# Attention of a transformer kernel: queries and keys as float32r halves in two row tiles, with another split of PSUM

### What does this kernel compute?

```python
qkv = (x @ w_qkv.T).reshape(B, N, 3, H, D).transpose(2, 0, 3, 1, 4)
q, k, v = (qkv[0], qkv[1], qkv[2])
N_c = context.shape[1]
kv = context.reshape(B, N_c, 2, H, D).transpose(2, 0, 3, 1, 4)
extra_k, extra_v = (kv[0], kv[1])
k = jnp.concatenate([extra_k, k], axis=2)
v = jnp.concatenate([extra_v, v], axis=2)
attn = jnp.einsum('bhnd,bhmd->bhnm', q * scale, k).astype(jnp.float32)
attn = jax.nn.softmax(attn, axis=-1).astype(dtype)
out = jnp.einsum('bhnm,bhmd->bhnd', attn, v)
out = out.transpose(0, 2, 1, 3).reshape(B, N, C)
return out @ w_proj.T + b_proj
```

### Which lines change?

Queries and keys become two float32r halves each, and three products of halves are stacked: 3 x 16 = 48 rows, with two more rows for the negated maxima. Heads go in pairs: one head of a pair lies on partitions 0 to 49, the other on 64 to 113, so that each matmul of scores or maxima has a half-height tile. One copy of the keys serves scores and maxima, in two buffers that alternate by head group. PSUM becomes three single banks for scores, one for the weighed values and a ring of two double banks for the maxima; a step has four 512-wide exponentials and two maxima reduced 1024 wide (two heads at once). The loops are written out. The core of the diff:

```diff
-SLOTS = 6
-K_RUNS = ((0, 3), (0, 2), (0, 1))
-Q_RUNS = ((0, 3), (1, 2), (2, 1))
-K_LOADS, Q_LOADS = len(K_RUNS), SLOTS
-SR = SLOTS * D
+HALF = P // 2
+PAIRS = G // 2
+K_RUNS = ((0, 2), (0, 1))
+Q_RUNS = ((0, 1), (0, 2))
+K_LOADS, Q_LOADS = 2 * len(K_RUNS), 2 * len(Q_RUNS)
+SR = 3 * D
+MR = 2
+KCOLS = KEYS + KEYS % 2
 E, RK, FF = 8, 64, 1024
 NF = FF // P
 NP = E // 2
 R8 = 8
 LN_EPS = 1e-5
 PR = 3
+SB = 3
...
-    qd = nc.dram_tensor("q_parts", (3 * D, HEADS, T), BF16)
-    kd = nc.dram_tensor("k_parts", (3 * D, HEADS, KPAD), BF16)
+    qd = nc.dram_tensor("q_parts", (2 * D, HEADS, T), F32)
+    kd = nc.dram_tensor("k_parts", (2 * D, HEADS, KPAD), F32)
...
-        sc_ps = [ctx.enter_context(nc.psum_tensor(f"sc_ps{i}", [P, 2, 512], F32)) for i in range(2)]
+        sc_ps = [ctx.enter_context(nc.psum_tensor(f"sc_ps{i}", [P, 512], F32)) for i in range(SB)]
         pv_ps = ctx.enter_context(nc.psum_tensor("pv_ps", [P, 512], F32))
-        mx_ps = [ctx.enter_context(nc.psum_tensor(f"mx_ps{i}", [P, 512], F32)) for i in range(3)]
-        tr_ps = mx_ps[2]
-        out_bank = [sc_ps[0][:, 0, :], sc_ps[0][:, 1, :], sc_ps[1][:, 0, :], sc_ps[1][:, 1, :]]
-        tr_bank = [pv_ps[:, :], mx_ps[0][:, :], mx_ps[1][:, :], tr_ps[:, :]]
+        mx_ps = [ctx.enter_context(nc.psum_tensor(f"mx_ps{i}", [P, 2, 512], F32)) for i in range(2)]
...
-        KX = sb("KX", [P, G, KEYS], BF16, att)
+        KB1 = sb("KB1", [P, PAIRS, KCOLS], F32, att)
...
-        KM = sb("KM", [P, G, KEYS], BF16, att)
-        QS = [sb(f"QS{i}", [P, G, QB], BF16, att) for i in range(NQ)]
+        QS2, QS3 = (sb(n, [P, PAIRS, QB], F32, att) for n in ("QS2", "QS3"))
+        sb("to_CP", [P, 3584 - 2 * PAIRS * QB], F32, att)
+        KB0 = sb("KB0", [P, PAIRS, KCOLS], F32, att)
+        QS0, QS1 = (sb(n, [P, PAIRS, QB], F32, att) for n in ("QS0", "QS1"))
+        QS = [QS0, QS1, QS2, QS3]
+        KB = [KB0, KB1]
...
+        WIDE = KEYS // CH
+        SPANS = [(c, t, j) for c in [*range(T // CH, WIDE), *range(T // CH)] for t in range(4) for j in range(PAIRS)]
+        for j in range(PAIRS):
+            SPANS.insert(16 + 16 * j, (WIDE, None, j))
+        OPS = len(SPANS)
+        assert OPS == 2 * KT
         LEAD = 4
 
-        def m_ops(kt):
-
-            at = range(M_OPS * (kt + LEAD) // KT, M_OPS * (kt + 1 + LEAD) // KT)
-            return [(1 + n // M_OPS, n % M_OPS) for n in at]
+        def m_op(i, kt, k):
+
+            n = 2 * (kt + LEAD) + k
+            return i + 1 + n // OPS, n % OPS
...
+            def load_q(i):
+                g, qb = divmod(i, NQ)
+                for s in range(2):
+                    heads = slice(g * G + s, g * G + G, 2)
+                    at = HALF * s
+                    for part, n in Q_RUNS:
+                        sp.dma_start(QS[qb][at:at + n * D, :, :], qd[D * part:D * (part + n), heads, qb * QB:(qb + 1) * QB]).then_inc(q_in[qb], 16)
+                        at += n * D
+
+            def load_k(g, c):
+                cols = slice(c * CH, min(c * CH + CH, KCOLS))
+                for s in range(2):
+                    heads = slice(g * G + s, g * G + G, 2)
+                    at = HALF * s
+                    for part, n in K_RUNS:
+                        sp.dma_start(KB[g % 2][at:at + n * D, :, cols], kd[D * part:D * (part + n), heads, cols]).then_inc(km_in[c], 16)
+                        at += n * D
+
+            def load_m(i):
+                sp.wait_ge(mrow_ready, i + 1)
+                for s in range(2):
+                    rows_s = mrow[s * MR * PAIRS:(s + 1) * MR * PAIRS, :]
+                    sp.dma_start(QS[i % NQ][HALF * s + SR:HALF * s + SR + MR, :, :], rows_s).then_inc(m_in, 16)
...
+            for i in range(BLOCKS):
+                g, qb = divmod(i, NQ)
+                sp.wait_ge(qk_mm, i * G * KT + 1)
+                if i + 2 < BLOCKS:
+                    load_q(i + 2)
+                if i == 0:
+                    sp.wait_ge(ones_ready, 4)
+                if qb == 0 and g + 1 < NG:
+                    for c in [*range(T // CH, NCH), *range(T // CH)]:
+                        load_k(g + 1, c)
+                if i + 1 < BLOCKS:
+                    load_m(i + 1)
...
-                    act.activation(PB[:, 0, :, bass.ds(t * P, P)], out_bank[w].rearrange("p (k t) -> p k t", k=4), ACT.Copy).then_inc(c_p0, 1)
-                if at := tile(i, u, 0):
-                    t, w = at
-                    act.wait_ge(c_r1, t + 1)
-                    act.activation(PB[:, 1, :, bass.ds(t * P, P)], rest[w][:, :].rearrange("p (k t) -> p k t", k=4), ACT.Copy).then_inc(c_p1, 1)
+                    act.activation(PB[:, 0, :, t * P:(t + 1) * P].bitcast(F32R), out_bank[w].rearrange("p (k t) -> p k t", k=4), ACT.Copy).then_inc(c_p0, 1)
...
+            keep_turned(0)
+            for i in range(BLOCKS):
+                for kt in range(KT):
+                    r = rows(kt)
+                    if kt == TURN + 1 and i + 1 < BLOCKS:
+                        keep_turned(i + 1)
+                    for h in range(G):
+                        n = (i * KT + kt) * G + h
+                        if h == 0 and px_free(kt, i) > 0:
+                            act.wait_ge(pv_mm, px_free(kt, i))
+                        act.wait_ge(qk_mm, n + 1)
+                        act.activation(PX[(KT * i + kt) % PR][0:r, h, :], sc_ps[n % SB][0:r, :], ACT.Exp,
+                                       scale=D ** -0.5).then_inc(exp_done, 1)
+                    if kt == 0 and i:
+                        evacuate(i - 1)
+            evacuate(BLOCKS - 1)
...
-                    v.tensor_tensor(out=rest[w][:, :].rearrange("p (k t) -> p k t", k=4),
-                                    in0=out_bank[w].rearrange("p (k t) -> p k t", k=4), in1=PB[:, 0, :, bass.ds(t * P, P)],
-                                    op=ALU.subtract).then_inc(c_r1, 1)
-                    link(v.tensor_copy(V[:, t, :], tr_bank[w][:, C:2 * C]))
-                    v.wait_ge(c_p1, t + 1)
-                    v.tensor_tensor(out=PB[:, 2, :, bass.ds(t * P, P)], in0=rest[w][:, :].rearrange("p (k t) -> p k t", k=4),
-                                    in1=PB[:, 1, :, bass.ds(t * P, P)], op=ALU.subtract).then_inc(c_p2, 1)
+                    v.tensor_copy(V[:, t, :], tr_bank[w][:, C:2 * C]).then_inc(c_v, 1)
+                    v.tensor_tensor(out=PB[:, 1, :, t * P:(t + 1) * P].bitcast(F32R),
+                                    in0=out_bank[w].rearrange("p (k t) -> p k t", k=4), in1=PB[:, 0, :, t * P:(t + 1) * P],
+                                    op=ALU.subtract).then_inc(c_p1, 1)
...
-            def maxima(g, qb, kt, part=slice(0, None)):
-
-                for k, (ahead, n) in list(enumerate(m_ops(kt)))[part]:
-                    if isinstance(g, int) and not 0 <= g * NQ + qb + ahead < NG * NQ:
-                        continue
-                    c, q = M_ORDER[n]
-                    v.wait_ge(mx_mm, (g * NQ + qb + ahead) * M_OPS + n + 1)
-                    v.reduce_max(mp[:, q, c:c + 1], ring_bank(("m", qb, kt, k))[:, 0:width(c)], AX).then_inc(mx_red, 1)
...
+            def maxima(i, n):
+
+                c, t, j = SPANS[n]
+                v.wait_ge(mx_mm, i * OPS + n + 1)
+                bank = ring_bank(("m", i, n))
+                if t is None:
+                    v.reduce_max(mp[:, :, c].rearrange("p (t s j) -> p s t j", t=4, s=2)[:, :, :, j],
+                                 bank[:, :, 0:4 * 66].rearrange("p s (t k) -> p s t k", t=4)[:, :, :, 0:KEYS - WIDE * CH], AX).then_inc(mx_red, 1)
+                else:
+                    v.reduce_max(mp[:, t * 4 + j:t * 4 + j + PAIRS + 1:PAIRS, c], bank[:, :, :], AX).then_inc(mx_red, 1)
...
+                    v.scalar_tensor_tensor(out=mst[:, :, :, 1, :].rearrange("p t s j -> p (t s) j").bitcast(F32R),
+                                           in0=mm[:, :, :, :].rearrange("p t s j -> p (t s) j"), scalar=-1.0,
+                                           in1=mst[:, :, :, 0, :].rearrange("p t s j -> p (t s) j"),
+                                           op0=ALU.mult, op1=ALU.subtract).then_inc(mst_ready, 1)
+
+                return [first, part_0, part_1]
...
+            def maxima(i, n):
+
+                c, t, j = SPANS[n]
+                g, qb = divmod(i, NQ)
+                if n == 0:
+                    pe.wait_ge(q_in[qb], 16 * Q_LOADS * (g + 1))
+                if qb == 0:
+                    pe.wait_ge(km_in[c], 16 * K_LOADS * (g + 1))
+                slot = ("m", i, n)
+                wait_ring(pe, slot)
+                bank = ring_bank(slot)
+                for s in range(2):
+                    row = slice(HALF * s, HALF * s + SR)
+                    if t is None:
+                        for tt in range(4):
+                            ins = pe.matmul(bank[:, s, 66 * tt:66 * tt + 66], QS[qb][row, j, tt * P:(tt + 1) * P].bitcast(F32R),
+                                            KB[g % 2][row, j, c * CH:KCOLS].bitcast(F32R), start=True, stop=True)
```

(171 more changed lines are left out.)

355 lines of the change are left out of this document (108 added, 247 removed).

### Where does the old version spend its time?

One profiled execution on the slowest core, in us unless ns is written; L12 is line 12 of the kernel. 1 busy time (PEld: TensorE's weight loads), 2 busy tenths in 40 slices (PEclk: granted clock), 3 DMA queues, 4 the chain that ended last, 5 costly groups with the idle time before them and its releaser, 6 DMA issues.

```text
span 1969.6 us, 29326 instructions
## 1 busy us (share of the span) xinstructions
PE 1856.8 (94%) x9841; PEld 655.1 (33%) x9841; DVE 1421.0 (72%) x2890; ACT 1138.7 (58%) x1341; POOL 43.0 (2%) x61
## 2 busy tenths in 40 slices
PE   3489899999999999999999999999999997999999
PEld 3358213333333333333233333333333224333333
DVE  5886998988888888888788888888888407022020
ACT  2324016666666666666566666666666883544543
POOL 0300300000000000000000000000000000000000
PEclk9799559999999999999899999999999998999999
DMA  6204600000311000121100012110000005000000
GB/s 196 95 1 118 141 9 1 9 1 9 58 41 35 1 10 1 24 51 34 35 1 10 1 27 49 37 30 1 9 1 1 1 13 180 0 11 11 0 11 11
DMA packets 58627, 62.77 MB, mean 32 GB/s; under 512 B 9722, under 2 KB 54524, under 8 KB 57980
## 3 DMA queue, kind: packets, MB, share of 16 engines
q1 hardware_dynamic: 55948, 57.78, 11.6%
q0 software_dynamic: 768, 2.10, 0.3%
q10 hardware_dynamic: 1776, 1.14, 0.3%
HBM read 48.15 MB, written 12.65 MB: 31 GB/s over the span
## 4 chain that ended last, share of the span: by engine, by line
PE 80%; DVE 13%; ACT 3%; issue 3%; SPq 1%; DMA 1%; DVEq 0%; ACTq 0%
PE pv_ps L1178 22%; PE mx_ps L1146 20%; PE sc_ps L1166 17%; PE sc_ps L1031 11%; DVE mp L911 7%; PE mx_ps L1031 5%; PE pv_ps L1031 3%; ACT PX L605 2%; DVE bn L759 1%; DVE xnew L772 1%; DMA V<-in_ctx 1%; SPq L341 0%; DVE tmp L763 0%; DVE X L767 0%; PE mx_ps L1185 0%
## 5 line engine op out<-in xcount | busy, mean ns | idle before, releaser
L911 DVE TENSOR_REDUCE mp<-mx_ps 128x1 f32<-128x512 f32 (+1 forms) x2048 | 1177.4, 627 | 148.1 <-PE mx_ps L1146 144.7
L605 ACT ACTIVATE PX<-sc_ps 128x1024 f32<-128x1024 f32 (+1 forms) x928 | 899.2, 1020 | 393.2 <-PE sc_ps L1166 392.5
L1146 PE MATMUL mx_ps<-KM,QS 96*128 96x512 bf16 (+1 forms) x2048 | 673.4, 376 | 17.6 <-DVE mp L911 10.1
L1166 PE MATMUL sc_ps<-QS,KX 99*128 99x512 bf16 (+1 forms) x1856 | 547.2, 381 | 5.5 <-issue 3.4
L1178 PE MATMUL pv_ps<-PX,Vg 128*32 128x512 f32 (+1 forms) x3712 | 496.4, 607 | 0.4 <-ACT PX L605 0.4
L1146 PEld LDWEIGHTS mx_ps<-KM,QS 96*128 96x128 bf16 x2048 | 184.4, 97 | 640.0 <-DVE mp L911 502.8
L1166 PEld LDWEIGHTS sc_ps<-QS,KX 99*128 99x128 bf16 (+1 forms) x1856 | 171.1, 99 | 204.6 <-ACT PX L605 38.9
L633 ACT ACTIVATE GE<-sc_ps 128x1024 f32<-128x1024 f32 x128 | 124.1, 1021 | 89.9 <-PE sc_ps L1031 89.9
L1031 PE MATMUL sc_ps<-UT,w1b 64*128 64x512 f32 x512 | 127.4, 616 | 3.6 <-ACT GE L633 3.6
L1178 PEld LDWEIGHTS pv_ps<-PX,Vg 128*32 128x32 f32 (+1 forms) x3712 | 73.1, 108 | 150.3 <-issue 133.9
L1014 DVE TENSOR_TENSOR Z<-pv_ps,CB 128x512 f32<-128x512 f32 x8 | 5.5, 691 | 121.3 <-PE pv_ps L1031 121.3
(11 more groups left out here) (153 smaller groups left out, 814.9 us busy)
## 6 DMA issues: line engine op xcount, KB each, us to landing
QS<-q_parts SPq DMA_DIRECT2D x96, 64.0 KB, 2.2
KM<-k_parts SPq DMA_DIRECT2D x28, 192.0 KB, 3.7
KX<-k_parts SPq DMA_DIRECT2D x28, 192.0 KB, 3.2
KM<-k_parts SPq DMA_DIRECT2D x28, 128.0 KB, 3.8
KX<-k_parts SPq DMA_DIRECT2D x28, 128.0 KB, 3.3
k_parts<-PB SPq DMA_DIRECT2D x12, 256.0 KB, 2.8
q_parts<-PB SPq DMA_DIRECT2D x12, 256.0 KB, 3.0
k_parts<-CP SPq DMA_DIRECT2D x3, 832.0 KB, 6.1
```

The lines of the kernel that those rows point to most:

```text
L605: act.activation(PX[kt % PR][0:r, 2 * p:2 * p + 2, :], sc_ps[p][0:r, :, :], ACT.Exp, scale=D ** -0.5).then_inc(exp_done, 1)
L911: v.reduce_max(mp[:, q, c:c + 1], ring_bank(("m", qb, kt, k))[:, 0:width(c)], AX).then_inc(mx_red, 1)
L1146: pe.matmul(ring_bank(("m", qb, kt, k))[:, 0:width(c)], QS[qj][0:SR, h, t * P:(t + 1) * P], KM[0:SR, h, c * CH:c * CH + width(c)], start=T ...
L1166: ins = pe.matmul(sc_ps[p][0:r, h % 2, :], KX[0:SR + 3, h, kt * P:kt * P + r], QS[qb][0:SR + 3, h, :], start=True, stop=True)
```

### How long did it take before?

| | |
|---|---|
| median of the runs | 1973.46 us |
| the profiled execution | 1971.46 us, its span 1969.6 us |
| TensorE matmuls busy | 1856.8 us (94%) |
| VectorE busy | 1421.0 us (72%) |
| ScalarE busy | 1138.7 us (58%) |
| GpSimd busy | 43.0 us (2%) |
| window 0 to 250 us | TensorE busy 173.59, VectorE 187.01, ScalarE 65.27; granted clock 0.83 |
| window 700 to 1300 us | TensorE busy 594.45, VectorE 526.58, ScalarE 403.67; granted clock 0.99 |
| first and last work of the attention's steps | first exponential at 289.48 us, last transposes of the output at 1620.3 us |

### What was predicted before the run?

TensorE, VectorE and ScalarE were all taken to need about 2.45 us a step, 2.65 with waits for banks. The terms summed as 1973 - 119 + 5 - 15 = 1844; the forecast was 1845 us, range 1770 to 1955.

### What happened to the run time?

Run time went up by 1.3%.

The changed kernel took 2001.85 us (median of 4 executions, 1984.72 to 2004.52) against 1973.24 (median of 4; one of them, of 7104.83 us, is an outlier without an explanation): 1.3% slower, ratio 1.0131 with a 95% interval of 1.0109 to 1.0153.

The account below looks back on a forecast made before the run.

Parts of the forecast that it names:

- 119 us less in the steps that carry maxima: Attention blocks with maxima: about 440 of 464 steps fall from 2.92 to 2.65 us each, 119 us less.
- 5 more in the last block: Last attention block, without maxima: held by ScalarE, it loses about 5 us.
- 15 less ahead of the attention: Stages before the attention: one piece less per tile and one key load instead of two give back about 15 us.
- a step at 2.65 us: Attention step with maxima: three engines near 2.45 us, waiting for each other's banks, so 2.65 instead of 2.92.
- 2.45 of TensorE's work: Attention step: about five pair slots, 1.45 us, plus the weighing, 1.00, where TensorE needed about 2.87 before.
- a float32r pair of half-height tiles at 0.29 us: Score and maximum matmuls: float32r at the bf16 price, two half-height tiles overlapping, 0.29 us a pair.
- 0.20 of waits for banks: Attention step: with two maximum banks and three score banks, engines sometimes wait for another, from 2.45 to 2.65 us.
- VectorE's 1.22 for a 1024-wide maximum: VectorE in an attention step: a 1024-wide maximum takes 1.22 us by estimate, two a step 2.45.
- ScalarE's 0.60 for a 512-wide exponential: ScalarE in an attention step: a 512-wide activation takes 0.60 us, four a step 2.2 to 2.4.
- The rival: Attention matmuls: float32r streams at float32 rate, pair 0.50 us, kernel near 2130; slower by over 2% given 0.19.

### Why was the prediction wrong?

The prediction of 1845 us had three terms: 119 us less in the steps that carry maxima, 5 more in the last block, 15 less ahead of the attention. They came out as 64 less, 58 more and 37 more. The step that failed by most is one that it left out: it priced the last block and the stages ahead of the attention as if TensorE's clock stayed as it was.

The main cause of the slower kernel is TensorE's clock. The change shortened the fifteen blocks that carry maxima by 64 us, and lost 58 us in the last block and 37 ahead of the attention. Of these 95 us, 80 came back in a kernel in which the clock was kept up in both places, where TensorE had run at 1.2 instead of 2.4 GHz; some 7 of the 80 are what the moved fills had cost by themselves. With the last block filled with matmuls that nobody reads, the kernel took 1961.47 us; with the start of the second linear stage mended as well (an idle stretch filled, two fills moved from GpSimd to ScalarE) it took 1923.29, where the kernel before took 1972.77 beside it.

**The step: the number right, by luck in its parts.** The prediction put a step at 2.65 us: 2.45 of TensorE's work, from a float32r pair of half-height tiles at 0.29 us and a weighing of 1.00, and 0.20 of waits for banks. The chain of the changed kernel shows steps of 2.67, all of it TensorE, with no wait in them. So TensorE's own part was 0.22 too low, the waits were not there, and the two errors cancelled. The two pairs of maxima took 0.62 us, so 0.31 a pair; the four scores took 1.07. The first of them, alone behind the weighing, took 0.43 us; its weight load of 0.18 us starts only as the weighing ends. VectorE's 1.22 for a 1024-wide maximum and ScalarE's 0.60 for a 512-wide exponential came out as estimated. The rival, float32r at the rate of a float32 instruction and a pair at 0.50, is refuted by the same chain.

**The saving from the steps: 64 us, not 119.** The term that failed was a subtraction, 2.92 less 2.65 us for 440 steps. The 2.92 was an average over whole blocks, edges included; the 2.65 was a bare step. A bare step of before, three of them in the chain from 909.39 to 918.01 us, is 2.87:

```profile
909.39 1.00 PE pv_ps L1178 x8
...
918.01 1.00 PE pv_ps L1178 x8
```

The average of after is 1205.3 / 15 / 29 = 2.77 us. A block takes 80.35 us where 29 steps of 2.67 would be 77.4, so its edges cost 3 us, where those of before, by the same working, cost 1.4. Bare steps saved about 87 us in fifteen blocks and the dearer edges took back some 23. The chain shows an edge where the ring of maximum banks, now two, is used for something else than maxima (start, us, what):

```profile
893.81 0.26 PE mx_ps L1069
894.07 0.02 issue
894.09 1.24 DVE mp L850
895.33 0.14 issue
895.47 0.51 PE mx_ps L1069 x2
...
897.42 0.44 DVE attn L883
897.86 0.14 issue
898.00 0.70 PE mx_ps L1069 x3
```

From 894.07 to 898.00 us the next matmul of maxima waits, except for 0.51 us, first for a reduction and then until VectorE has read the turned output out of the other bank. TensorE takes its instructions in order, so scores and weighing wait with it. That a third bank would save this is argued from the chain and was not tried.

**The last block: +58 us, not +5.** The prediction had ScalarE pace it, with one clock throughout. Its first steps, at full clock, took 2.55 and 2.67 us, which would make the block 74 to 77 us, 6 to 10 more than before. But then the granted clock fell to 0.50 at about 1533 us, 13 us after the last maximum, and stayed there to the end of the block; a step took 4.12 us, the weighing 1.86 instead of 1.00. That the clock was the main cause and not the result of the hand-over of score banks is shown by adding work: with two pairs of unread matmuls a step the clock stayed at 1.00 and the block took 84.2 us instead of 125.4. What is left over the 67.7 of before, 16.5 us, is in part the hand-over: in that block TensorE still waits once a step for one of four short exponentials, and a step is 2.67 us against 2.33 on average. Why the clock fell is open. The kernel before has a last block without maxima too and kept 1.00 in it. Two things differ there, and they were not told apart: its score matmuls contract 99 rows and not 50, and TensorE is busy for 65.91 of 69.00 us, where the changed kernel, just before the fall, is busy for 8.46 of 10 us and waits about 0.5 us a step.

**Ahead of the attention: +37 us, not -15.** The prediction counted the pieces and loads saved, and neither the new fill nor the clock. Of the 37, 33.9 arise by the end of the second linear stage. Two things were found that drop the clock at its start. One is 5.6 us in which TensorE has nothing to do while the layer norm's scale is worked out. The kernel before has this too: its profiled execution was back at full clock by 108 us, and its executions near 2001 us, 15 of 39 beside the experiments, seem to pay for it with about 30 us, since with the stretch filled none of ten executions took so long. The other is new: GpSimd's two fills of 6.3 us each, under which two VectorE operations, usually 0.41 us, lasted 6.1 us each on average, so that TensorE was busy for only 6.8 of 12 us. In the changed kernel either is enough in the executions that were traced. With only the idle stretch filled the clock fell during the fills; with only the fills gone it had fallen before 102 us; with both gone the stage's last matmul started at 139.5 us instead of 176.7. The changed kernel also pays more often: of the 14 executions with the fills gone and the idle stretch left in, none was short enough for a stage at full clock (ten took 1975.87 to 2003.85 us, and four with the last block filled as well 1950.23 to 1965.32, where a full clock gave 1923), while 24 of the 39 of the kernel before were. What makes that difference is open. So is one execution of the changed kernel of 1984.72 us, with a mean clock of 0.926 against 0.914 to 0.916 of the other three: it was not traced.

The saving of 15 us that was forecast did not come even with both clocks kept up; that kernel is 1.4 us ahead of the kernel before when the attention's blocks begin. One reason stands in the traces. Behind the second linear stage VectorE is busy for 71.1 instead of 78.2 us until the first copy of maxima, but TensorE's first maximum starts 11.7 us after the last matmul that makes queries, keys and values, at 247.1 us, and not 4.6 us after it as before. With TensorE's wait for the value tile's ones moved behind these maxima, TensorE started at 235.5 us, but VectorE still waited until 243.3 for the stores of the query parts.

The Trainium skill's GPSIMD Engine Reference, in Specifications, says that GpSimd's SBUF interfaces are shared with VectorE, with contention for VectorE's instructions in a two-port mode or with two SBUF inputs. The 6.1 us for a tensor_scalar from SBUF to SBUF agrees, though no run shows its mode, and so does a reduction of a few elements that took its usual 0.16 us, begun 0.2 us into the second fill.

The sum with the measured terms: 1973 - 64 + 58 + 37 = 2004 us, where 2001.85 was measured. With both clocks kept up, the trace of 1921.3 us has 1.4 us less ahead of the attention than before, 61.5 less in the fifteen blocks, 16.6 more in the last and 2.0 less behind it, 48.3 less in all.

### What carries over to other kernels?

When a change makes TensorE's work shorter, look at the granted clock in the stretches where TensorE now does less or has just stood idle: here the block without maxima and the first tiles after a gap. Take a mean step and a bare step from the same kind of rows before subtracting them, or the edges of the blocks are saved on paper only. And place a GpSimd fill where no chain through VectorE's SBUF operations feeds TensorE, or give it to an engine with slack, as was done here with ScalarE.

### What did the runs show of the hardware?

A low clock can last through dense work: in the changed kernel TensorE's matmuls were busy from 150 to 176 us for 26.00 of 26.00 us at a granted clock of 0.50, and from 1530 to 1650 us for 110.63 of 120 us at 0.52, without the clock coming back. More matmuls in the last block kept it at 1.00 there; in the second linear stage that took six more matmuls ahead of it and the two fills moved, and the clock was 0.91 to 0.92. The Trainium skill's page TensorE: Matmul & The Clock Gate says, in its part on the HAM clock gate, that "the default state is throttled, and activity releases the throttle". The falls after the idle stretch and under the fills agree. In the two windows above the activity did not release it, and here the measurement decides.

Float32r matmuls of 48 or 50 rows and 512 columns were much cheaper than float32 ones: a pair in two half-height tiles took 0.31 us, where a pair of float32 instructions in such tiles took 0.50 (512 of them in 127.5 us), and a float32 matmul is two instructions in these kernels' traces (eight records for the four matmuls of a weighing).

Not every VectorE operation is held up by a GpSimd fill. Under a fill of 32x7300 float32 elements a tensor_scalar from SBUF to SBUF waited for the fill's end, 6.1 us on average instead of 0.41, while a reduction of 128x8 elements took its usual 0.16.
